# Routed-expert stages: a slot column on GpSimd, and a combination with transposes and a VectorE residual

**Trace summary.** One profiled execution on the slowest core, in us unless ns is written; L12 is line 12 of the kernel. 1 busy time (PEld: TensorE's weight loads), 2 busy tenths in 40 slices (PEclk: granted clock), 3 DMA queues, 4 the chain that ended last, 5 costly groups with the idle time before them and its releaser, 6 DMA issues. The chain is left out here.

```text
span 4689.1 us, 102271 instructions
## 1 busy us (share of the span) xinstructions
PE 4283.3 (91%) x37599; PEld 2827.0 (60%) x37599; DVE 3328.5 (71%) x5060; ACT 3126.7 (67%) x5723; POOL 1999.0 (43%) x2268
## 2 busy tenths in 40 slices
PE   8989888899979996999999998699979999999888
PEld 6767556556757774444444444566657667776665
DVE  6768777467764335999999995733369966666747
ACT  6878677467774335999999997833368844444356
POOL 4444255114416771555555550077724312212327
PEclk9999899899989998999999999899999999999999
DMA  3000000000021114000000001211130000000110
GB/s 105 3 2 3 2 1 1 1 6 10 3 62 43 53 52 118 1 1 1 1 1 1 1 1 54 81 49 52 52 92 3 3 1 2 1 2 2 58 57 37
DMA packets 123887, 118.84 MB, mean 25 GB/s; under 512 B 19600, under 2 KB 104080, under 8 KB 122640
## 3 DMA queue, kind: packets, MB, share of 16 engines
q1 hardware_dynamic: 106000, 76.62, 5.3%
q0 software_dynamic: 17408, 35.69, 2.5%
HBM read 81.84 MB, written 30.41 MB: 24 GB/s over the span
## 5 line engine op out<-in xcount | busy, mean ns | idle before, releaser
L1367 POOL DMA_INDIRECT L_ffn_xg<-L_ffn_xrows,L_ffn_take x272 | 263.2, 968 | 282.5 <-DVE L_ffn_take L1662 200.3
L2553 POOL TENSOR_TENSOR L_xattn_E<-L_xattn_E,L_xattn_rz 128x1024 f32<-128x1024 f32 x64 | 123.8, 1934 | 471.1 <-DVE L_xattn_rz L2773 471.1
L1373 POOL DMA_INDIRECT L_ffn_yrows<-L_ffn_yo,L_ffn_put x272 | 268.4, 987 | 100.9 <-issue 64.3
L1431 PEld LDWEIGHTS L_ffn_ps<-L_ffn_early_down,L_ffn_mT 128*128 128x128 f32 x1904 | 247.7, 191 | 105.0 <-issue 78.0
L2061 POOL TENSOR_TENSOR L_attn_dn<-L_attn_ex,L_attn_den 128x504 f32<-128x504 f32 x64 | 130.5, 2039 | 354.6 <-issue 264.6
L1411 PE MATMUL L_ffn_ps<-L_ffn_up,L_ffn_xT 128*128 x544 | 260.2, 560 | 17.4 <-DVE L_ffn_xT L1699 6.1
L1431 PE MATMUL L_ffn_ps<-L_ffn_early_down,L_ffn_mT 128*128 x1904 | 259.0, 276 | 2.6 <-DVE L_ffn_yo L1692 1.3
L1856 PE MATMUL L_attn_ps<-L_attn_mix,L_attn_wck 128*128 128x512 f32 x512 | 240.6, 592 | 0.0
L1521 ACT ACTIVATE L_ffn_mT<-L_ffn_ps 128x512 f32<-128x512 f32 x136 | 81.2, 597 | 236.5 <-PE L_ffn_ps L1420 236.5
L1871 PE MATMUL L_attn_ps<-L_attn_rl,L_attn_wcv 128*128 128x512 f32 x512 | 234.4, 600 | 0.0
L1681 DVE TENSOR_TENSOR L_ffn_m<-L_ffn_b,L_ffn_ps 128x512 f32<-128x512 f32 x136 | 93.6, 688 | 187.8 <-PE L_ffn_ps L1411 187.8
(11 more groups left out here) (626 smaller groups left out, 13509.7 us busy)
## 6 DMA issues: line engine op xcount, KB each, us to landing
L_ffn_row_hot<-L_ffn_yrows SPq DMA_DIRECT2D x32, 256.0 KB, 2.9
L_ffn_col_hot<-L_ffn_yrows SPq DMA_DIRECT2D x32, 256.0 KB, 3.3
L_ffn_w<-in_L_ffn_e_W SPq DMA_DIRECT2D x32, 256.0 KB, 4.5
L_ffn_xrows<-L_ffn_xtok SPq DMA_DIRECT2D x42, 192.0 KB, 2.1
L_ffn_xg<-L_ffn_xrows,L_ffn_take POOLq DMA_INDIRECT x272, 2.5
L_ffn_yrows<-L_ffn_yo,L_ffn_put POOLq DMA_INDIRECT x272, 2.3
main_x<-in_xT SPq DMA_DIRECT2D x8, 512.0 KB, 7.3
main_ctx<-in_ctxT SPq DMA_DIRECT2D x4, 1024.0 KB, 11.9
```

Of the source, the lines that this page charges most:

```text
L1367: pool.indirect_dma_start(xg[t % RING][:], None, xrows, bass.IndirectOffsetOnAxis(ap=take[:, t:t + 1], axis=0)) \
L1373: pool.indirect_dma_start(yrows, bass.IndirectOffsetOnAxis(ap=put[:, t:t + 1], axis=0), yo[t % RING][:], None).then_inc(scattered[t % RING ...
L1431: g = pe.matmul(ps[1][:, 3, 0:P], mT[u][0:rows[a], a * P:(a + 1) * P], down[a][:, bass.ds(at, P)], start=(a == 0), stop=(a == FT - 1))
L2553: pool.tensor_tensor(E[u][:, j], E[u][:, j], rz[u][:, j].rearrange("p (a o) -> p a o", o=1).to_broadcast([P, 8, P]), ALU.mult).then_inc(no ...
```

**Timings so far.**

| what | value |
|---|---|
| time, median of 3 (lowest to highest) | 4696.02 us (4695.35 to 4698.61) |
| profiled execution: its time, its span | 4691.46 us, 4689.1 us |
| TensorE busy | 4283.3 us, 91% of the span |
| VectorE busy | 3328.5 us, 71% |
| ScalarE busy | 3126.7 us, 67% |
| GpSimd busy | 1999.0 us, 43% |
| granted TensorE clock, mean | 0.963 of full speed |

**Computes.**

```python
def _L2_ffn_ref(x, Wg, bg, W1, b1, W2, b2):
    xt = x.reshape(-1, D_)
    logits = xt @ Wg + bg
    scores = jax.nn.softmax(logits, axis=-1)
    topk_probs, topk_idx = jax.lax.top_k(scores, K)
    h = jnp.einsum('nd,edh->enh', xt, W1) + b1[:, None, :]
    h = jax.nn.gelu(h, approximate=False)
    eo = jnp.einsum('enh,ehd->end', h, W2) + b2[:, None, :]
    eo = jnp.transpose(eo, (1, 0, 2))
    sel = jnp.take_along_axis(eo, topk_idx[:, :, None], axis=1)
    out = jnp.einsum('nk,nkd->nd', topk_probs, sel)
    return out.reshape(B_, S_, D_)
...
x = _layernorm(x + _L1_ffn_ref(x, ...), axis=-1)
...
x = _layernorm(x + _L2_ffn_ref(x, ...), axis=-1)
```

**Modification.** In the table, column 4 of each group is made by GpSimd instead of VectorE, with a semaphore of its own, and the gather indices (`take`) are worked out straight from PSUM ahead of the scatter indices (`put`); GpSimd waits for `put` only at its first scatter. In the combination TensorE only transposes the weighted sums; VectorE adds the residual to PSUM in a step of its own, `residual`, into `left(q)` in SBUF, a part of the tile `up` that is no longer used; squaring and closing read from there. ScalarE weighs three of the four blocks of a unit instead of two. The places of squaring, variance, root and closing in the orders are other ones.

```diff
@@ -1312,6 +1312,7 @@
         wide_ready, loaded, route, shifted, exp_ready, hot_ready, second_ready, count_mm, hi_ready, row_ready, apart_ready, col_ready = (
             s.sem(x) for x in ("wide_ready", "loaded", "route", "shifted", "exp_ready", "hot_ready", "second_ready",
                                "count_mm", "hi_ready", "row_ready", "apart_ready", "col_ready"))
+        pool_ready, taking, residual_ready = (s.sem(x) for x in ("pool_ready", "taking", "residual_ready"))
         inv_mm, table, taken, slot_begun, chosen = (s.sem(x) for x in ("inv_mm", "table", "taken", "slot_begun", "chosen"))
         tok_mm, tok_ready, summed, centered = (s.sem(x) for x in ("tok_mm", "tok_ready", "summed", "centered"))
         row_stored = [s.sem(f"row_stored{v}") for v in range(4)]
@@ -1328,6 +1329,9 @@
         n_loads = 2
         GROUPS = 2 * NT // 8
         parts3 = [range(j, min(j + 3, NT)) for j in range(0, NT, 3)]
+
+        def left(q):
+            return up[:, (q % 4) * CT:(q % 4 + 1) * CT]
 
         @block.sync
         def _(sp):
@@ -1357,7 +1361,16 @@
 
         @block.gpsimd
         def _(pool):
-            pool.wait_ge(table, 2)
+            pool.wait_ge(hi_ready, 2)
+            for g in range(GROUPS):
+                if g >= 3:
+                    pool.wait_ge(inv_mm, g - 2)
+                for n in range(4, 5):
+                    j = 8 * g + n
+                    h = pool.tensor_scalar(col_hot[g % 3][:, n, :], iota[:], hi[:, j:j + 1], ticket[:, j:j + 1],
+                                           ALU.is_equal, ALU.mult)
+                h.then_inc(pool_ready, 1)
+            pool.wait_ge(taking, 1)
             for v in range(4):
                 pool.wait_ge(row_stored[v], 16 * len(parts3[v::4]))
 
@@ -1369,6 +1382,8 @@
                     .then_inc(gathered[t % RING], 16)
 
             def scatter(t):
+                if t == 0:
+                    pool.wait_ge(table, 2)
                 pool.wait_ge(y_ready, t + 2)
                 pool.indirect_dma_start(yrows, bass.IndirectOffsetOnAxis(ap=put[:, t:t + 1], axis=0),
                                         yo[t % RING][:], None).then_inc(scattered[t % RING], 16)
@@ -1394,6 +1409,7 @@
             for g in range(GROUPS):
                 pe.wait_ge(row_ready, g + 1)
                 pe.wait_ge(col_ready, g + 1)
+                pe.wait_ge(pool_ready, g + 1)
                 for n in range(8):
                     r = pe.matmul(ps[1][:, 2, 0:SLOTS], row_hot[g % 3][:, n, :], col_hot[g % 3][:, n, :],
                                   start=(g == 0 and n == 0), stop=(g == GROUPS - 1 and n == 7))
@@ -1438,12 +1454,10 @@
 
             def gather_sum(q):
                 if q >= 4:
-                    pe.wait_ge(closed, q - 3)
+                    pe.wait_ge(residual_ready, q - 3)
                 pe.wait_ge(mixed, q + 1)
                 for a in range(4):
-                    xc = ps[q // 2 % 2][:, q % 2, a * P:(a + 1) * P]
-                    pe.matmul(xc, k["center"][:], xres[:, q * CT + a * P:q * CT + (a + 1) * P], start=True, stop=False)
-                    g = pe.matmul(xc, ya[q % 4][:, a, :], ident[:], start=False, stop=True)
+                    g = pe.transpose(ps[q // 2 % 2][:, q % 2, a * P:(a + 1) * P], ya[q % 4][:, a, :], ident[:])
                 g.then_inc(xc_mm, 1)
 
             def variance(q):
@@ -1453,7 +1467,7 @@
                 pe.matmul(ps[q // 2 % 2][:, 2 + q % 2, :], k["avg"][:], sq[q % 3], start=True, stop=True) \
                     .then_inc(var_mm, 1)
 
-            staggered(NQ, 2.7, (1.4, gather_sum), (5.5, variance))
+            staggered(NQ, 2.7, (1.4, gather_sum), (6.8, variance))
 
         @block.scalar
         def _(act):
@@ -1533,14 +1547,14 @@
             def weigh(q):
                 v = q % 4
                 act.wait_ge(y_loaded[v], 32 * (q // 4 + 1))
-                for a in range(2):
+                for a in range(3):
                     j = 4 * q + a
                     z = act.activation(ya[v][:, a, :], ya[v][:, a, :], ACT.Identity, scale=wt[:, 0, j:j + 1])
                 z.then_inc(weighed, 1)
 
             def square(q):
-                act.wait_ge(xc_mm, q + 1)
-                act.activation(sq[q % 3], ps[q // 2 % 2][:, q % 2, :], ACT.Square).then_inc(sq_ready, 1)
+                act.wait_ge(residual_ready, q + 1)
+                act.activation(sq[q % 3], left(q), ACT.Square).then_inc(sq_ready, 1)
 
             def rstd(q):
                 act.wait_ge(var_mm, q + 1)
@@ -1550,7 +1564,7 @@
                 act.wait_ge(ln_ready, q + 1)
                 act.activation(rs[q % 3], rs[q % 3], ACT.Exp, scale=-0.5).then_inc(rs_ready, 1)
 
-            staggered(NQ, 2.7, (0, weigh), (3.3, square), (6.4, rstd))
+            staggered(NQ, 2.7, (0, weigh), (5.0, square), (7.4, rstd))
 
         @block.vector
         def _(dve):
@@ -1641,7 +1655,7 @@
                     dve.wait_ge(inv_mm, g - 2)
                 dve.tensor_tensor(row_hot[g % 3][:], iota8, lo[:, 8 * g:8 * g + 8]
                                   .rearrange("p (n o) -> p n o", o=1).to_broadcast([P, 8, P]), ALU.is_equal)
-                for n in range(5):
+                for n in range(4):
                     j = 8 * g + n
                     h = dve.tensor_scalar(col_hot[g % 3][:, n, :], iota[:], hi[:, j:j + 1], ticket[:, j:j + 1],
                                           ALU.is_equal, ALU.mult)
@@ -1653,13 +1667,14 @@
             dve.tensor_scalar(up_at[:], owner[:], float(UP), None, ALU.mult)
             dve.tensor_scalar(bias_at[:], owner[:], float(P), None, ALU.mult).then_inc(table, 1)
             dve.wait_ge(inv_mm, GROUPS)
-            then(dve.tensor_copy(inv[:], ps[1][:, 2, 0:SLOTS]))
+            found = ps[1][:, 2, 0:SLOTS]
+            then(dve.tensor_scalar(pad[:], found, T + 0.5, -float(T), ALU.is_gt, ALU.mult))
+            then(dve.tensor_tensor(pad[:], pad[:], found, ALU.add))
+            dve.tensor_scalar(take[:], pad[:], 1.0, 0.0, ALU.subtract, ALU.max).then_inc(taking, 1)
+            then(dve.tensor_copy(inv[:], found))
             then(dve.scalar_tensor_tensor(pad[:], inv[:], 0.5, dump[:], ALU.is_lt, ALU.mult))
             then(dve.tensor_tensor(pad[:], pad[:], inv[:], ALU.add))
-            then(dve.tensor_scalar(put[:], pad[:], 1.0, None, ALU.subtract))
-            then(dve.tensor_scalar(pad[:], inv[:], T + 0.5, -float(T), ALU.is_gt, ALU.mult))
-            then(dve.tensor_tensor(pad[:], pad[:], inv[:], ALU.add))
-            dve.tensor_scalar(take[:], pad[:], 1.0, 0.0, ALU.subtract, ALU.max).then_inc(table, 1)
+            dve.tensor_scalar(put[:], pad[:], 1.0, None, ALU.subtract).then_inc(table, 1)
             dve.wait_ge(exp_ready, 2)
             then(dve.tensor_reduce(small[:, 1, :], over_experts(pr), AX, ALU.add))
             then(dve.reciprocal(small[:, 2, :], small[:, 1, :]))
@@ -1706,7 +1721,7 @@
             def mix(q):
                 v = q % 4
                 dve.wait_ge(y_loaded[v], 32 * (q // 4 + 1))
-                for a in range(2, 4):
+                for a in range(3, 4):
                     j = 4 * q + a
                     z = dve.tensor_scalar(ya[v][:, a, :], ya[v][:, a, :], wt[:, 0, j:j + 1], None, ALU.mult)
                 z.then_inc(half_sum, 1)
@@ -1718,12 +1733,16 @@
                                                  ALU.mult, ALU.add)
                 z.then_inc(mixed, 1)
 
+            def residual(q):
+                dve.wait_ge(xc_mm, q + 1)
+                dve.tensor_tensor(left(q), xres[:, q * CT:(q + 1) * CT], ps[q // 2 % 2][:, q % 2, :], ALU.add) \
+                    .then_inc(residual_ready, 1)
+
             def close(q):
                 dve.wait_ge(rs_ready, q + 1)
-                dve.tensor_tensor(xres[:, q * CT:(q + 1) * CT], ps[q // 2 % 2][:, q % 2, :], rs[q % 3], ALU.mult) \
-                    .then_inc(closed, 1)
-
-            staggered(NQ, 2.7, (0, mix), (8.0, close))
+                dve.tensor_tensor(xres[:, q * CT:(q + 1) * CT], left(q), rs[q % 3], ALU.mult).then_inc(closed, 1)
+
+            staggered(NQ, 2.7, (0, mix), (3.9, residual), (10.0, close))
 
 
 def rwkv(nc, k, d, ahead=()):
```

**Forecast.** It took VectorE to bound the table and a ring through fixed orders, 3.35 us a unit, the combination. Savings of 2 x (3.3 column + 1.0 gather indices + 3.2 combination) = 15 us gave 4681 us, range 4672 to 4691.

**Outcome.** Change in run time: +1.6%.

| kernel | median (lowest to highest) | profiled execution: time, span | mean clock |
|---|---|---|---|
| before | 4696.23 us (4695.35 to 4698.61) | 4691.46 us, 4689.1 us | 0.963 |
| after | 4770.36 us (4769.47 to 4772.3) | 4769.47 us, 4767.0 us | 0.945 |

The change made the kernel 74 us slower: ratio 1.0165, 95% interval 1.0153 to 1.0177. 4681 us was forecast, with a range up to 4691.

What follows compares the result with a forecast made beforehand.

Steps and rivals of the forecast that it cites:

- What bounds the combination before: Combination: no engine is full; closing, mixing, eight products, variance and root form a ring that sets 3.35 us a unit.
- What the new orders do: Combination: ScalarE's 2.85 us plus hand-offs gives an estimated 3.15 us a unit, 0.2 x 16 = 3.2 us a stage gained.
- a shorter TensorE part: Combination: dropping four centring products shortens TensorE's part, busy 12.52 of 15 us before; no cost was counted.
- replaces a wait: Combination: the residual add, 0.7 us, enters VectorE's order but replaces a wait there (VectorE waits 1.74 us before the second closing).
- The strongest other way that the forecast named: Combination: squaring waits for the added VectorE step, 3.9 us a unit, 18 us more against 9 saved, 4705 us; slower, chance 0.05.
- The table: Inverse slot table: VectorE sets the pace, so moving one column to GpSimd saves 3.3 us a stage; earlier gather indices save 1.0.
- 1.0 us for the gather indices: After the table: two steps instead of six precede the first gather, some 1.2 us sooner, of which 1.0 us a stage counts.
- The cap that the forecast put on the column: Table: the column's 4.5 us is limited because ScalarE stands only 3.5 us behind VectorE; 3.3 us a stage counted.

**Why the prediction was wrong.**

**Main cause.** The change put the steps of the combination on TensorE in an order that closes a ring through three engines: variance(q-1), root, square(q), weighing(q+2), mixing(q+2), transposes(q+2), variance(q), where q numbers the units of 512 tokens. One unit went through it at a time, 6.96 us a unit where it was 3.35 us. Moving the variance's place from 6.8 to 6.7, nothing else, brought the kernel from 4770.36 to 4697.79 us. With this ring kept and TensorE held at full clock by three unused products a unit, a unit took 5.59 us, so about 62% of the added 3.61 us are the order (5.59 - 3.35 = 2.24 us), and the rest, 1.37 us, is a clock of 0.50. That kernel took 4736.8 us in its one execution. In both traces the one unit in the middle that the tie spared took far less than its neighbours at the same clock: 4.03 us and not 6.96 at 0.50, 3.37 us and not 5.59 at 1.00.

**What bounds the combination before: right.** The forecast said that no engine was full and that a ring through the fixed orders set 3.35 us a unit. The trace before bears it out. Between the closing at 1800.05 us and the one at 1806.75 us stand mixing, the eight products, variance and root, each released by the one before or right behind it:

```profile
1801.16 1.14 DVE L1717 SCALAR_TENSOR_TENSOR L_ffn_row_hot<-L_ffn_col_hot,L_ffn_wt,L_ffn_row_hot 128x128 f32<-128x128 f32 x4
...
1802.45 0.46 PE L1445 MATMUL L_ffn_ps<-main_x,main_center 128*128 128x128 f32 x2 [1.11 <-DVE L_ffn_row_hot L1717]
...
1804.31 1.02 PE L1453 MATMUL L_ffn_ps<-L_ffn_pr,main_avg 128*128 128x512 f32 x2
...
1805.37 0.69 ACT L1549 ACTIVATE L_ffn_hot<-L_ffn_ps,main_misc 128x512 f32<-128x512 f32 x1 [0.27 <-PE L_ffn_ps L1453]
```

One turn takes 6.70 us and comes back two units later, which is 3.35 us a unit.

**What the new orders do: wrong; this step failed.** The forecast dropped the centring products from the old ring, added hand-offs to ScalarE's work of 2.85 us and said 3.15 us a unit, 3.2 us gained a stage. But the change also moved four places, and so replaced the ring. The new orders were never written out. A list of `2.7 q + place` for each engine would have shown the tie at 6.8 = 1.4 + 2 x 2.7, the variance behind the transposes of two units later for ten of sixteen units, and ScalarE's weighing between them. The two combinations became 39.66 and 38.70 us longer than with the table part alone.

**ScalarE waits though it has other work: a consequence of fixed orders.** In the slow unit ScalarE sat idle 4.22 us until the variance came, with the weighing of a later unit behind it in its order, whose loads are issued right after the transposes of the unit four before it. The Trainium skill, in Perfetto Trace Analysis, section Tensor Engine Instruction (MATMUL, LD_WEIGHTS), calls ScalarE, VectorE and GpSimd strict FIFO. The trace agrees: in the units read, the 0.97 us weighing never overtook the waiting root.

**TensorE's clock: not in the forecast, which counted a shorter TensorE part as harmless.** Before, TensorE was busy 12.52 of 15 us in the combination at a granted clock of 1.00 (2.4 GHz). After the change it was busy 7.50 of 20 us at 0.50 (1.2 GHz), and the variance pair took 1.92 us where it takes 1.02 us at full clock. Even without the tie the clock stayed at 0.50 for a part of the combinations, a unit took 4.03 us there, and the whole change just broke even with before (4697.79 against 4695.21 us). The centring products were replaceable work, but they had helped to hold the clock: between 1790 and 1800 us it was 1.00 with the old combination, 0.50 with the new one, and 1.00 with the new one and three unused products a unit. Low work did not always mean a low clock, though. In the kernel without the tie it was 0.50 while TensorE was busy 7.83 of 10 us, and 20 us later 1.00 with 5.21 of 10 us. With one unused product a unit added back, and no tie, the kernel took 4688.87 us. The Trainium skill, in TensorE: Matmul & The Clock Gate, section What's actually happening, says "the default state is throttled, and activity releases the throttle"; the trace agrees in so far as unused products, and no other edit, took the clock from 0.50 to 1.00 in that stretch of the changed kernel.

**The added residual step "replaces a wait": wrong.** VectorE's order had the residual of a unit behind the mixing of the next one, and ScalarE's had the squaring ahead of a later weighing. That closed a second ring, hidden under the first: weighing 0.97, mixing 1.14, residual 0.68, squaring 0.54 us and the hand-offs, 3.38 us a unit. So with the tie gone and the clock at 1.00 from 1790 us on, the combination took 58.40 us, against 58.01 us with the old combination: no gain. Only with the residual put ahead of the later mixing did a unit take 3.08 us and the kernel 4681.92 us, 0.34% less than before. That is near the 4681 us of the forecast, but it belongs to another kernel, with two places moved and a product added for the clock. The 3.15 us a unit is near what the engines can do; the orders of the change did not let them.

**The strongest other way that the forecast named** was that squaring waits for the added VectorE step, 3.9 us a unit and 4705 us in all. That wait exists, but it is the second ring with 3.38 us. It is not what made the kernel slower, and the loss was some eight times as large as the 9 us that it named.

**The table: right in mechanism, small by a fifth.** The forecast gave 3.3 us for the column and 1.0 us for the gather indices a stage. The first stage's table and indices took 43.86 us before and 38.49 us after, 5.37 us less: 4.17 us in the table (from the first one-hot rows to the first index step, 1378.73 to 1420.73 us before and 1376.84 to 1414.67 us after) and 1.20 us in the index steps (1.86 us before, 0.66 us after). Alone this part took the kernel from 4695.21 to 4685.3 us, 9.9 us, as against 8.6 forecast; the interval of that ratio, 0.9969 to 0.9988, holds both. The cap that the forecast put on the column (ScalarE 3.5 us behind VectorE) was too tight: ScalarE, busy 38.20 us in the table before, was busy only 37.43 of 37.86 us in the one after, so the limit itself moved by 0.8 us.

**What stays open.** The combinations hold 78.4 of the 82.4 us of span between the kernel after and the one with the table part alone. The other 4 us lie behind them, 1.8 us between the two combinations and 2.3 us behind the second; the executions of the kernel with the table part alone lie up to 9 us apart, so no cause can be read from so little. The split between order and clock rests on one execution at full clock. The two are not simply added: moving the one place gave back 72.6 us, and holding the clock gave back 33.6 us (4770.36 to 4736.8 us), more together than the 85 us between the kernel after and the one with the table part alone. Why the clock came back in the middle of the first combination without the tie, and hardly in the second, no run shows.

**What to carry to other kernels.**

Where engines run fixed orders, a change of places is a change of the dependency graph. Write out the order of every engine for a few units and look for the rings that come back one or two units later; the one with the most time per unit sets the pace. A tie of two places (here 6.8 against 1.4 + 2 x 2.7) is settled by the last digit of a float or by the place in the list, and cost about 73 us. The sum of busy times gives a floor, here 2.85 us a unit on ScalarE; the ring gave 6.96 us. Before work is taken from TensorE, ask whether its clock lives on it: the same two variance products took 1.02 or 1.92 us. And test for the next ring once the first is cut, since here a second one at 3.38 us lay right under it.

**What the runs showed of the hardware.**

GpSimd's column was far dearer than VectorE's. The groups by line of the kernel after, from 1376.8 to 1411.6 us (count | busy us, mean ns):

```profile
L1370 POOL TENSOR_SCALAR L_ffn_col_hot<-main_iota,L_ffn_hi,main_ticket 128x136 f32<-128x136 f32 x16 | 34.5, 2170 | 59.0 <-DVE L_ffn_neg_hi L1650 59.0
...
L1660 DVE TENSOR_SCALAR L_ffn_col_hot<-main_iota,L_ffn_hi,main_ticket 128x136 f32<-128x136 f32 x64 | 18.0, 343 | 0.0
```

The same instruction on 128x136 elements took GpSimd 2.17 us and cost VectorE 18.0 / 64 = 0.28 us. A group lasts 37.86 / 16 = 2.37 us, so one column fits on GpSimd and, by this estimate, two would not. Another GpSimd instruction of this kernel, over 128x512 elements, took 2.00 us (L703 in the page): it subtracts a constant and multiplies by one per-partition scalar. So the cost did not go by the number of elements alone: a column with about a quarter of them, with a comparison and a product by two per-partition scalars, took longer. Which of these differences costs the time, no run shows.
